# The last down projection in four tiles, two of them ahead of the last transposes

## The chip, the cores and the metric

The kernel runs on all 8 cores of one Trainium2 chip, one launch for the whole batch. Each core has five engines that run their own instruction streams and meet at semaphores: PE (TensorE, matmul), DVE (VectorE), ACT (ScalarE), POOL (GpSimd) and SP (SyncE, which here only issues transfers). The time is the device time of a launch in microseconds, which is that of the slowest core. Before the change it is 531.98 us, the median of three runs (531.86 to 532.34).

## The reference

Two transformer layers over x of shape (8, 512, 128). The first has softmax attention with 16 heads and a feed-forward part with 8 experts and a capacity; the second has attention with biases and a feed-forward part whose matmuls work on values that are rounded in blocks of 16 to a grid of 4-bit floats. Only the end of the second layer matters here:

```python
def fp4_linear(x, w):
    xq = fp4_quant_dequant(x)        # blocks of 16 along the last dim, scale = max/6
    wq = fp4_quant_dequant(w)
    return jnp.einsum('bsk,nk->bsn', xq, wq)
gate = fp4_linear(x, w_gate)         # 128 -> 352
y = fp4_linear(x, w_up)              # 128 -> 352
h = jax.nn.silu(gate) * y
return fp4_linear(h, w_down)         # 352 -> 128, added to x outside
```

## The kernel before

Each core runs the first attention over all eight sequences (its own first, so that the experts' capacity can be counted without talk between cores), then the experts and the second layer for its own sequence of 512 tokens. The tokens lie in four tiles of 128 (`NT = 4`), one token a partition; token and tile are interleaved so that a partition holds four consecutive tokens of the output.

The order of the work is written out by hand. `SCHEDULE` is a list of (step, piece, unit); each engine's block walks the same steps (`for step in STEPS`) and issues its own part of every piece in that order, so the list gives the order of every engine's queue. Waits on semaphores stand inside the pieces. The last unit (`LAST`) ends with the pieces of `GATED` (L116 to L126):

- `hid` 0 to 3 (DVE): the hidden values of a tile, 352 wide; `hmax`, `hscale`, `hrec`, `hlow` (DVE): maxima and scales, for two tiles at a time (index 0: tiles 0 and 1, index 1: tiles 2 and 3);
- `fqh`, `hmagic`, `fmh`: division by the scale, rounding, multiplication by the scale into `hq`. For tiles 0 and 1 `fqh` and `fmh` run on POOL, for tiles 2 and 3 on DVE (L315, L752 to L765). The last multiplications are one instruction a tile, L764;
- `hqT` 0 to 3: PE transposes a tile of hq (three transposes, padded to 384), ACT copies it to SBUF (L1071);
- `down` 0 and 1: PE multiplies by `wd_T` (L1328), three matmuls a tile, two tiles a piece; fp32 matmuls of this kind stand in the trace as two instructions each; DVE adds x3 (`x_after`) into `y_out` (L1619); SP stores two tiles a transfer (L839 to L844).

In PE's queue the steps 134 to 140 read hqT 0, hqT 1, hqT 2, hqT 3, down 0, down 1. `SOURCE` (L267) names the piece whose copy a PE piece waits for: down 0 waits for the copy of hqT 1, down 1 for that of hqT 3. PSUM banks are given out in turn by `banks()`, so every piece has its own bank and waits only for that bank's former reader.

Between its own pieces PE issues warming pieces (`WARM`, L138; `keep_warm`, L1102): matmuls of constants into `ps_pv` that nothing reads, each group behind a wait for a named event. The last group at step 133 is five such matmuls behind "hm1", the end of DVE's `hmagic` for tiles 2 and 3; it stands directly ahead of hqT 0. In the trace tiles are named by their tensor: `hq`, `hm` and `y_out` lie in `prob`, `hid` and `hqT` in `hidden`, and the PSUM banks are `ps_ring` and `ps_s`.

Of the kernel before, what the change touches and what calls it, by code (L numbers as in the profile page):

```python
# [6 lines left out]
P = 128  # L7
T, D = 512, 128
NT = T // P
# [3 lines left out]
E = 8  # L13
# [3 lines left out]
IC = IP // P  # L17
# [38 lines left out]
ALU = mybir.AluOpType  # L56
# [8 lines left out]
OWN, LAST = 0, CORES  # L65
# [41 lines left out]
         for t in range(NT) for a in range(2)}  # L107
# [14 lines left out]
    (119, ("up", 3)), (120, ("hrec", 0)), (121, ("hid", 2)), (122, ("hlow", 0)), (123, ("fqh", 0)), (124, ("hid", 3)),  # L122
    (125, ("hmax", 1)), (126, ("hmagic", 0)), (127, ("fmh", 0)), (128, ("hscale", 1)), (129, ("hrec", 1)),
    (130, ("hlow", 1)), (131, ("fqh", 1)), (132, ("hmagic", 1)), (133, ("fmh", 1)), (134, ("hqT", 0)),
    (135, ("hqT", 1)), (137, ("hqT", 2)), (138, ("hqT", 3)), (139, ("down", 0)), (140, ("down", 1)),
]  # L126


# [14 lines left out]
           (-32, ("warm", 8, "first_q")), (-29, ("warm", 6, "first_v")),  # L143
# [3 lines left out]
}  # L147


# [90 lines left out]
def banks():  # L240
# [3 lines left out]
    for step in STEPS:  # L244
# [5 lines left out]
        for piece, unit in AT_STEP[step]:  # L250
# [13 lines left out]
BANK = banks()  # L264


SOURCE = {("h", 0, 0): ("xgT",), ("y", 0, 0): ("h", E - 1, 1), ("silu", 0): ("xqT", 0), ("silu", 2): ("xqT", 1), ("down", 0): ("hqT", 1),  # L267
          ("down", 1): ("hqT", NT - 1), ("logits",): ("xT", 2)}


XN_READER, _last = {}, None
# [104 lines left out]
def two_layers(nc, x, wq0, wk0, wv0, wp0, bp0, wr, br, w1, b1, w2, b2,  # L376
               wq1, bq1, wk1, bk1, wv1, bv1, wo1, bo1, wg, wu, wd, earlier, out):
    with ExitStack() as ctx:
# [3 lines left out]
        def sem(name):  # L382
# [31 lines left out]
        wd_T = sb("wd_T", [P, IC, P])  # L414
# [35 lines left out]
        xgT = sb("xgT", [P, T])  # L450
        xn = sb("xn", [P, NT, D])
        xT = sb("xT", [P, T])
# [31 lines left out]
        silu2, hm, y_out, hq = (free[:, at:at + n * w].rearrange("p (n w) -> p n w", n=n)  # L484
                                for at, n, w in ((0, NT, I), (NT * I, NT, I), (2 * NT * I, NT, D),
                                                 (2 * NT * I + T, NT, IP)))
        hid, hqT = (hidden[:, at:at + n * w].rearrange("p (n w) -> p n w", n=n)
                    for at, n, w in ((0, NT, I), (NT * I, NT, IP)))
# [85 lines left out]
        stored = sem("stored")  # L574
# [43 lines left out]
        def wait_copied(engine, piece, unit):  # L618
            engine.wait_ge(copied[BANK[piece, unit]], fills(piece, unit))
# [5 lines left out]
        def wait_filled(engine, piece, unit):  # L625
            engine.wait_ge(filled[BANK[piece, unit]], fills(piece, unit))
# [143 lines left out]
        @block.sync  # L770
        def _(sp):
            for step in STEPS:
                for piece, unit in AT_STEP[step]:
                    kind, slot = piece[0], unit % 2
                    if kind == "load":
                        if unit > 0:

                            sp.wait_ge(xb_ready, unit)
                        sp.dma_start(x0[:, :, :], x[unit].rearrange("(p t) d -> p t d", t=NT)).then_inc(x_loaded, 16)
                        if unit == 0:  # L780
                            for dst, src in qkv_loads:
                                sp.dma_start(dst[:], src).then_inc(qkv_weights_in, 16)
                            sp.dma_start(bo[0][:], bp0.partition_broadcast(P)).then_inc(bo_in, 16)
                    if kind == "loads":
                        if piece[1] == 0:

                            sp.wait_ge(raw_zeroed, 1)
                        for dst, src in loads[piece[1]]:
                            sp.dma_start(dst, src).then_inc(weights_in[piece[1]], 16)
                    if kind == "biases":  # L790
                        for dst, src in bias_loads[4 * piece[1]:4 * piece[1] + 4]:
                            sp.dma_start(dst, src, allow_slow_non_contiguous=True).then_inc(biases_in, 16)
                    if kind == "raw":
                        for n, c, src in raw_loads:
                            sp.dma_start(raw[0:src.shape[0], n, P * c:P * (c + 1)], src).then_inc(raw_in, 16)
                        sp.dma_start(raw[:, 2, 0:I], wd).then_inc(raw_in, 16)
                    if kind == "zeros":

                        wait_filled(sp, ("turned", U - 1), unit - 2)
                        for g in range(G):  # L800
                            sp.dma_start(qkx[slot][NEG::8, 2 * g:2 * g + 2, 0, :], zeros[32 * g:32 * (g + 1), :])\
                              .then_inc(qk_rows[slot][g], 16)
                    if kind == "rows" and unit == LAST:
                        send_rows(sp, piece[1], unit, 0)
                    if kind == "rows" and unit < LAST:
                        g = piece[1]
                        if unit < 2 and g == 0:

                            sp.wait_ge(ones_rows[unit], 1)
                        if unit == 2 and g == 0:  # L810

                            sp.wait_ge(consts_ready, N_FIRST)
                        if unit >= 2 and g == 0:

                            wait_filled(sp, ("turned", U - 1), unit - 2)
                        if at := tile_at(step, 0):

                            sp.wait_ge(max_done, upto("pair", at[0], at[1] // PAIR))
                        of_group = slice(2 * g, 2 * g + 2)
                        source = slice(32 * g, 32 * (g + 1))  # L820
                        for n in FIRST_ROW_ORDER if unit == OWN else ROW_ORDER:

                            sp.wait_ge(parts_ready[0], 3 * unit + QPART[n] + 1)
                            sp.wait_ge(parts_ready[1], 3 * unit + KPART[n] + 1)
                            q_and_k = slice(QPART[n], 3 + KPART[n] + 1, 3 + KPART[n] - QPART[n])
                            sp.dma_start(qkx[slot][n::8, of_group, :, :], parts[source, q_and_k, :])\
                              .then_inc(qk_rows[slot][g], 16)
                        if unit >= 2:
                            sp.dma_start(qkx[slot][NEG::8, of_group, 0, :], zeros[source, :])\
                              .then_inc(qk_rows[slot][g], 16)  # L830
                    if kind == "neg":
                        g, hs = (piece[1] // 2, [piece[1] % 2]) if unit == LAST else (piece[1], range(2))


                        wait_copied(sp, piece, unit)
                        for h in hs:
                            of_heads = slice(32 * h, 32 * (h + 1))
                            sp.dma_start(qx[slot][NEG::16, 2 * g + h, :], negT[of_heads, :]).then_inc(neg_rows[h], 16)
            for a in range(2):  # L839

                wait_copied(sp, ("down", a), LAST)
                ts = slice(2 * a, 2 * a + 2)
                sp.dma_start(out.rearrange("(p t) d -> p t d", t=NT)[:, ts, :], y_out[:, ts, :]).then_inc(stored, 16)
            sp.wait_ge(stored, 2 * 16)  # L844


        @block.gpsimd
# [233 lines left out]
        def _(pe):  # L1081
            te = nc.tensor
# [41 lines left out]
            for step in STEPS:  # L1124
                at = tile_at(step, 0)
                if at and at[1] % PAIR == 0:
# [19 lines left out]
                    warm = 2 if unit == OWN and u < LAG else 1 if unit == LAST and u < LAST_LAG else 0  # L1146
                else:
                    scores, warm = [], 0
# [10 lines left out]
                for a in range(2):  # L1159

                    if turned:
# [3 lines left out]
                                  start=True, stop=True).then_inc(filled[bank], 1)  # L1165
                    if scores:
                        out, q, k = scores[1 - a]
                        last = te.matmul(out, q, k, start=True, stop=True)  # L1168
# [3 lines left out]
                for unit, b, cols in columns_at(step):  # L1172
# [10 lines left out]
                    for hh in range(HG):  # L1183
                        last = te.matmul(ps_pv[SQUARE * hh:SQUARE * (hh + 1), cols],  # L1184
                                         window(unit % 2, kt, HG * g + hh), prob[:, b % P_RING, hh, cols],
                                         start=(g % WITH == kt == cols.start == 0),
# [4 lines left out]
                for piece, unit in AT_STEP[step]:  # L1191
# [131 lines left out]
                            last = te.transpose(ps[:, P * c:P * (c + 1)], hq[:, t, P * c:P * (c + 1)], ident[:])  # L1323
                        last.then_inc(ps_filled, 1)
                    if kind == "down":
                        for n in range(2):
                            for c in range(IC):
                                last = te.matmul(ps[:, P * n:P * (n + 1)],  # L1328
                                                 hqT[:, 2 * piece[1] + n, P * c:P * (c + 1)], wd_T[:, c, :],
                                                 start=(c == 0), stop=(c == IC - 1))  # L1330
                        last.then_inc(ps_filled, 1)
                    if kind == "wT":
                        n = piece[1]
# [10 lines left out]
        def _(dve):  # L1344
            ve = nc.vector
# [31 lines left out]
            for step in STEPS:  # L1377
# [7 lines left out]
                for at, piece, unit in vector_reads_at(step):  # L1385
# [224 lines left out]
                    if kind == "hmagic":  # L1610

                        dve.wait_ge(hv_ready, a + 1)
                        magic_of(hm[:, ts, :], hid[:, ts, :]).then_inc(hm_ready, 1)
                    if kind == "down":
                        wait_filled(dve, piece, unit)
                        if piece[1] == 0:
                            wait_copied(dve, ("rest",), unit)
                        ts = slice(2 * piece[1], 2 * piece[1] + 2)
                        ve.tensor_tensor(y_out[:, ts, :], ps[:, 0:2 * D].rearrange("p (t d) -> p t d", t=2),  # L1619
                                         x3[:, ts, :], ALU.add).then_inc(ps_copied, 1)  # L1620
                    if kind == "wscale":

                        dve.wait_ge(raw_in, 16 * (len(raw_loads) + 1))
# [62 lines left out]
```

## Time and profile before

| what | us |
|---|---|
| median of three runs | 531.98 (531.86 to 532.34) |
| the profiled execution, its own time | 532.78 |
| its span on the slowest core (core 2) | 531.1 |
| spans of the eight cores | 527.2 to 531.1 |
| PE busy on core 2 | 477.9 (90%) |
| DVE busy | 451.3 (85%) |
| ACT busy | 354.7 (67%) |
| POOL busy | 194.5 (37%) |

The span is measured from the first to the last instruction of a core; what lies around it belongs to the launch. The mean granted clock of TensorE was 0.980 of full on core 2 and up to 0.994 on others. PE counts as busy while a matmul is in its pipeline, so the shares of busy time are upper bounds of its work. The shares are averages over attention, experts and the second layer; the stage that the change touches is the last 2% of the span.

### The profile page before, as it was taken

The page shows a single profiled execution, that of the slowest core. Times are in us where ns is not written, and L with a number is a line of the kernel's source. Part 1 is how long each engine was busy: PE and PEld are TensorE (multiplying, and loading weights), DVE is VectorE, ACT ScalarE, POOL GpSimd, SP SyncE. Part 2 cuts the span into 40 slices and gives each one's busy share as a digit, 9 for nine tenths or more (in the row PEclk, how much of TensorE's full clock was granted, in tenths as well). Part 3 has the DMA queues.
Part 4 walks back from the last instruction along what each step waited for, and adds up shares of the span by engine and source line. Part 5 has one row for each costly group of instructions (what it writes and reads, how often), then busy time and mean ns, then how long its engine had stood idle before and what let it go on. Part 6 is the DMA issues. An engine that isn't in the chain of part 4 may idle for free.

```text
span 531.1 us, 9866 instructions; the slowest of 8 cores (527.2 to 531.1 us)
## 1 busy us (share of the span) xinstructions
PE 477.9 (90%) x3178; PEld 156.3 (29%) x3178; DVE 451.3 (85%) x666; ACT 354.7 (67%) x739; POOL 194.5 (37%) x350
## 2 busy tenths in 40 slices
PE   7789999988999999999999999898887966888975
PEld 3122222222332232323223222321222731111533
DVE  5798999987999999999999989899979448884485
ACT  3038887877788878878887777688786121878221
POOL 5827135512643273164328225501145033111123
PEclk9799999999999999999999999999999899799999
DMA  1442320132032103202410320121000005000000
GB/s 40 99 81 80 82 44 21 34 75 46 3 76 45 36 11 77 65 6 70 91 36 7 82 48 22 31 62 44 2 6 9 1 5 116 1 4 3 0 2 20
DMA packets 25698, 21.00 MB, mean 40 GB/s; under 512 B 8296, under 2 KB 23216, under 8 KB 25648
## 3 DMA queue, kind: packets, MB, share of 16 engines
q1 hardware_dynamic: 24688, 19.59, 16.0%
q10 hardware_dynamic: 960, 0.79, 0.7%
q8 instruction: 26, 0.43, 0.4%
q14 instruction: 24, 0.20, 0.1%
HBM read 4.43 MB, written 0.26 MB: 9 GB/s over the span
## 4 chain that ended last, share of the span: by engine, by line
PE 61%; DVE 16%; issue 11%; ACT 6%; POOLq 3%; DMA 2%; POOL 1%; DVEq 0%; SPq 0%; ACTq 0%
PE ps_pv L1184 21%; PE ps_ring L1164 19%; DVE negmax L1383 7%; ACT prob L985 5%; PE ps_s L1168 5%; PE ps_ring L1248 4%; PE ps_ring L1295 2%; PE ps_ring L1237 2%; PE ps_ring L1257 2%; PE ps_ring L1099 2%; DVE stats L1402 1%; PE ps_ring L1206 1%; PE ps_ring L1305 1%; PE ps_pv L1105 1%; POOLq L683 1%
## 5 line engine op out<-in xcount | busy, mean ns | idle before, releaser
L1383 DVE TENSOR_REDUCE negmax<-ps_s 128x2 f32<-128x1024 f32 x288 | 344.9, 1212 | 31.6 <-PE ps_s L1168 26.3
L985 ACT ACTIVATE prob<-ps_ring 128x512 f32<-128x512 f32 x576 | 309.7, 604 | 66.2 <-PE ps_ring L1164 60.5
L1164 PE MATMUL ps_ring<-qkx 64*128 64x512 bf16 x576 | 190.0, 387 | 17.5 <-ACT prob L985 5.9
L1168 PE MATMUL ps_s<-qkx 64*128 64x512 bf16 x576 | 188.3, 390 | 5.6 <-DMA qkx<-parts 3.4
L1184 PE MATMUL ps_pv<-prob,vx 128*32 128x512 f32 (+1 forms) x1248 | 157.1, 579 | 3.7 <-ACT prob L985 1.3
L1164 PEld LDWEIGHTS ps_ring<-qkx 64*128 64x128 bf16 x576 | 42.4, 93 | 184.1 <-issue 86.0
L658 POOL TENSOR_TENSOR negparts<-negmax,one 128x16 bf16<-128x16 f32 (+1 forms) x40 | 10.1, 252 | 190.0 <-DVE negmax L1383 171.8
L1105 PE MATMUL ps_pv<-zeros,identb 128*128 128x512 bf16 x151 | 43.2, 412 | 12.8 <-POOL identb L855 2.6
L1168 PEld LDWEIGHTS ps_s<-qkx 64*128 64x128 bf16 x576 | 40.4, 93 | 14.6 <-DVE negmax L1383 6.5
L995 ACT ACTIVATE negT<-ps_ring 64x128 bf16<-64x128 bf16 (+1 forms) x38 | 10.2, 270 | 44.6 <-PE ps_ring L1206 44.6
L1184 PEld LDWEIGHTS ps_pv<-prob,vx 128*32 128x32 f32 x1248 | 25.5, 108 | 44.6 <-issue 28.8
L1105 PEld LDWEIGHTS ps_pv<-zeros,identb 128*128 128x128 bf16 x151 | 13.4, 101 | 34.6 <-issue 21.5
L1422 DVE STREAM_TRANSPOSE pv_turned<-ps_pv 128x512 f32<-128x512 f32 x18 | 12.7, 706 | 12.3 <-PE ps_pv L1184 12.3
L899 POOL TENSOR_SCALAR var_eps<-moments 128x4 f32<-128x4 f32 x17 | 4.0, 235 | 47.4 <-DVE moments L1409 47.3
L660 POOL TENSOR_TENSOR qk_rest<-qk_f,parts 128x512 f32<-128x512 f32 x15 | 17.3, 1156 | 7.6 <-ACT qk_f L1029 5.4
L901 POOL TENSOR_TENSOR rstd<-var_eps,power 128x4 f32<-128x4 f32 x17 | 17.6, 1033 | 2.5
L668 POOL TENSOR_TENSOR parts<-qk_rest,parts 128x512 bf16<-128x512 f32 x15 | 17.4, 1159 | 2.5 <-issue 2.5
L658 POOL TENSOR_TENSOR parts<-qk_f,one 128x512 bf16<-128x512 f32 x14 | 14.6, 1039 | 5.8 <-ACT prob L985 5.0
L696 POOL TENSOR_TENSOR xn<-xc,rstd 128x512 f32<-128x512 f32 x14 | 14.5, 1039 | 2.3 <-issue 0.5
L1206 PEld LDWEIGHTS ps_ring<-identb,negparts 128*128 128x128 bf16 x38 | 3.6, 96 | 34.9 <-issue 25.8
L1237 PE MATMUL ps_ring<-wo,oT 128*128 128x128 f32 x64 | 12.0, 318 | 0.4 <-DVE oT L1438 0.4
L1029 ACT ACTIVATE qk_f<-ps_ring 128x256 f32<-128x256 f32 x28 | 11.0, 393 | 1.6 <-PE ps_ring L1248 1.6
(241 smaller groups left out, 438.7 us busy)
## 6 DMA issues: line engine op xcount, KB each, us to landing
qkx<-parts SPq DMA_DIRECT2D x204, 64.0 KB, 2.0
x_before<-in_x SPq DMA_DIRECT2D x8, 256.0 KB, 2.9
qkx<-negT SPq DMA_DIRECT2D x72, 8.0 KB
w_sb<-in_w SPq DMA_DIRECT2D x2, 512.0 KB
qkx<-zeros SPq DMA_DIRECT2D x28, 32.0 KB, 1.9
qkx<-parts ACTq DMA_DIRECT2D x12, 64.0 KB, 2.2
out<-prob SPq DMA_DIRECT2D x2, 128.0 KB, 1.8
raw<-in_wd SPq DMA_DIRECT2D x1, 176.0 KB, 3.2
```

The costliest lines, as they stand in the source:

```text
L658: op.tensor_tensor(part(0), src, one[:].to_broadcast(list(src.shape)), ALU.mult).then_inc(done, 1)
L660: op.tensor_tensor(rest, src, part(0), ALU.subtract)
L668: op.tensor_tensor(part(2), rest, part(1), ALU.subtract).then_inc(done, 1)
L901: gp.tensor_tensor(rstd[:, n, :], var_eps[:, n, :], power[:], ALU.pow)\
L985: sc.activation(prob[:, b % P_RING, hh, :], ps_side[bank], ACT.Exp).then_inc(copied[bank], 1)
L1105: te.matmul(ps_pv[:], identb[:], zeros[:], start=True, stop=True)
L1164: te.matmul(ps_side[bank], kx[slot][rows, h2, P * kt:P * (kt + 1)], qx[slot][rows, h2, :], start=True, stop=True).then_inc(filled[bank], 1)
L1168: last = te.matmul(out, q, k, start=True, stop=True)
L1184: last = te.matmul(ps_pv[SQUARE * hh:SQUARE * (hh + 1), cols], window(unit % 2, kt, HG * g + hh), prob[:, b % P_RING, hh, cols], start=(g ...
L1237: last = te.matmul(ps[:, P * t:P * (t + 1)], oT[:, P * t:P * (t + 1)], wo[layer][:], start=True, stop=True)
L1248: te.matmul(ps[:, tokens_of(piece)], wqk[layer]["qk".index(kind)][:], xT[:, tokens_of(piece)], start=True, stop=True)\
L1383: ve.tensor_reduce(negmax[:, unit % 2, u + 1 - PAIR:u + 1], ps_s[pair_place(unit, u)][:], X, ALU.max, negate=True).then_inc(max_done, 1)
```

## The change

The piece `down` is one tile instead of two, so there are four. Down 0 and down 1 stand at step 136, after hqT 1 and ahead of hqT 2; down 2 and 3 stand at 139 and 140 after hqT 3. Each waits for the copy of its own tile alone. DVE adds each tile by itself, SP stores tiles 0 and 1 in one transfer and tiles 2 and 3 in one each. The five warming matmuls behind "hm1" are taken out.

```diff
-    (135, ("hqT", 1)), (137, ("hqT", 2)), (138, ("hqT", 3)), (139, ("down", 0)), (140, ("down", 1)),
+    (135, ("hqT", 1)), (136, ("down", 0)), (136, ("down", 1)), (137, ("hqT", 2)), (138, ("hqT", 3)), (139, ("down", 2)),
+    (140, ("down", 3)),
...
-           (130, ("warm", 5, "hrec1")), (131, ("warm", 5, "hv1")), (133, ("warm", 5, "hm1"))],
+           (130, ("warm", 5, "hrec1")), (131, ("warm", 5, "hv1"))],
...
-SOURCE = {..., ("down", 0): ("hqT", 1), ("down", 1): ("hqT", NT - 1), ("logits",): ("xT", 2)}
+SOURCE = {..., ("logits",): ("xT", 2)}
+SOURCE.update({("down", t): ("hqT", t) for t in range(NT)})
...
-            for a in range(2):
-                wait_copied(sp, ("down", a), LAST)
-                ts = slice(2 * a, 2 * a + 2)
+            for ts in (slice(0, 2), slice(2, 3), slice(3, 4)):
+                for t in range(ts.start, ts.stop):
+                    wait_copied(sp, ("down", t), LAST)
                 sp.dma_start(out.rearrange("(p t) d -> p t d", t=NT)[:, ts, :], y_out[:, ts, :]).then_inc(stored, 16)
-            sp.wait_ge(stored, 2 * 16)
+            sp.wait_ge(stored, 3 * 16)
...
                     if kind == "down":
-                        for n in range(2):
-                            for c in range(IC):
-                                last = te.matmul(ps[:, P * n:P * (n + 1)],
-                                                 hqT[:, 2 * piece[1] + n, P * c:P * (c + 1)], wd_T[:, c, :],
-                                                 start=(c == 0), stop=(c == IC - 1))
+                        t = piece[1]
+                        for c in range(IC):
+                            last = te.matmul(ps[:, 0:P], hqT[:, t, P * c:P * (c + 1)], wd_T[:, c, :],
+                                             start=(c == 0), stop=(c == IC - 1))
                         last.then_inc(ps_filled, 1)
...
                     if kind == "down":
+                        t = piece[1]
                         wait_filled(dve, piece, unit)
-                        if piece[1] == 0:
+                        if t == 0:
                             wait_copied(dve, ("rest",), unit)
-                        ts = slice(2 * piece[1], 2 * piece[1] + 2)
-                        ve.tensor_tensor(y_out[:, ts, :], ps[:, 0:2 * D].rearrange("p (t d) -> p t d", t=2),
-                                         x3[:, ts, :], ALU.add).then_inc(ps_copied, 1)
+                        ve.tensor_tensor(y_out[:, t, :], ps[:, 0:D], x3[:, t, :], ALU.add).then_inc(ps_copied, 1)
```

## Rows read from the trace of the kernel before

**Rows 1.** Spans and mean granted clock of the cores, the two longest.

```profile
core 2: 531.1 us, clock 0.980
core 5: 529.2 us, clock 0.987
```

**Rows 2.** The chain that ended last, its end: start us, us, what.

```profile
524.70 0.95 PE ps_s L1323 x6
525.65 2.69 PE ps_s L1328 x24
528.37 0.42 DVE prob L1619
```

**Rows 3.** Timeline from 528.0, SP's issue of the second store.

```profile
528.82 0.34 SPq L843 DMA_DIRECT2D out<-prob  x1
```

**Rows 4.** DMA issues: count, KB each, median us from issue to landing.

```profile
qkx<-parts SPq DMA_DIRECT2D x204, 64.0 KB, 2.0
...
qkx<-zeros SPq DMA_DIRECT2D x28, 32.0 KB, 1.9
...
out<-prob SPq DMA_DIRECT2D x2, 128.0 KB, 1.8
```

**Rows 5.** Timeline from 521.0: start us, us, engine, line, operation, names, shapes, count, [idle before].

```profile
520.22 1.91 POOL L764 TENSOR_TENSOR prob<-hidden,hscale 128x352 f32<-128x352 f32 x2
...
521.63 1.24 PE L1105 MATMUL ps_pv<-zeros,identb 128*128 128x512 bf16 x5 [1.60 <-DVE prob L1370]
...
522.71 0.82 PE L1323 MATMUL ps_ring<-ident,prob 128*128 128x128 f32 x6
...
523.24 0.87 ACT L1071 ACTIVATE hidden<-ps_ring 128x384 f32<-128x384 f32 x2 [11.47 <-PE ps_ring L1323]
523.92 0.96 DVE L764 TENSOR_TENSOR prob<-hidden,hscale 128x352 f32<-128x352 f32 x2
...
524.70 0.95 PE L1323 MATMUL ps_s<-ident,prob 128*128 128x128 f32 x6 [1.17 <-DVE prob L764]
525.25 0.93 ACT L1071 ACTIVATE hidden<-ps_s 128x384 f32<-128x384 f32 x2 [1.14 <-PE ps_s L1323]
...
525.49 2.84 PE L1328 MATMUL ps_s<-wd_T,hidden 128*128 128x128 f32 x24
```

**Rows 6.** Timeline, an earlier copy on ACT and the matmul that waited for it.

```profile
508.63 0.38 ACT L1000 ACTIVATE xT<-ps_s 128x256 f32<-128x256 f32 x1 [0.26 <-PE ps_s L1099]
...
509.16 2.01 PE L1314 MATMUL ps_s<-wgu_T,xT 128*128 128x352 f32 x6 [0.56 <-ACT xT L1000]
```

**Rows 7.** DVE's groups, shapes apart: count, busy us, mean ns, idle before.

```profile
L764 DVE TENSOR_TENSOR prob<-hidden,hscale 128x352 f32<-128x352 f32 x2 | 1.0, 524 | 0.1
...
L1619 DVE TENSOR_TENSOR prob<-ps_s,x_after 128x256 f32<-128x256 f32 x2 | 0.8, 424 | 3.1 <-PE ps_s L1328 3.1
...
L1537 DVE SCALAR_TENSOR_TENSOR routed<-ps_ring,gate,routed 128x128 f32<-128x128 f32 x3 | 1.1, 351 | 0.3
```

**Rows 8.** Windows of the tail: length; PE, PEld, DVE, ACT, POOL busy; PEclk, DMA, GB/s.

```profile
515.00:518.00 3.00, 1.30 (x7) 0.48 (x6) 2.76 (x6) 0.00 (x0) 2.00 (x2) 1.00 0.00 0
518.00:521.50 3.50, 2.03 (x10) 0.71 (x8) 3.38 (x3) 0.00 (x0) 3.36 (x3) 1.00 0.00 0
521.50:524.00 2.50, 1.89 (x11) 1.14 (x11) 2.27 (x3) 0.76 (x2) 0.63 (x1) 1.00 0.00 0
```

**Rows 9.** Windows around two earlier falls of the granted clock, same columns.

```profile
452.00:459.00 7.00, 6.53 (x30) 1.22 (x29) 5.66 (x5) 5.12 (x11) 0.80 (x4) 0.52 0.01 1
...
485.00:489.70 4.70, 3.06 (x22) 0.81 (x21) 0.00 (x0) 4.56 (x11) 0.20 (x1) 1.00 0.01 2
489.70:493.10 3.40, 3.40 (x28) 0.88 (x28) 0.00 (x0) 1.99 (x4) 0.00 (x0) 0.51 0.00 0
```

**Rows 10.** One form of matmul, from 489.8 to 493.1 and from 494.0 to 500.0.

```profile
L1184 PE MATMUL ps_pv<-prob,vx 128*32 128x256 f32 x24 | 3.0, 627 | 0.1
...
L1184 PE MATMUL ps_pv<-prob,vx 128*32 128x256 f32 x36 | 2.3, 382 | 0.2 <-ACT prob L985 0.2
```

More of the change, by code:

```diff
@@ L264 @@
 BANK = banks()
-SOURCE = {("h", 0, 0): ("xgT",), ("y", 0, 0): ("h", E - 1, 1), ("silu", 0): ("xqT", 0), ("silu", 2): ("xqT", 1), ("down", 0): ("hqT", 1),
-          ("down", 1): ("hqT", NT - 1), ("logits",): ("xT", 2)}
+SOURCE = {("h", 0, 0): ("xgT",), ("y", 0, 0): ("h", E - 1, 1), ("silu", 0): ("xqT", 0), ("silu", 2): ("xqT", 1), ("logits",): ("xT", 2)}
+SOURCE.update({("down", t): ("hqT", t) for t in range(NT)})
 XN_READER, _last = {}, None
```

## The prediction

> **What bounds the kernel now.** I read the cores first. Core 2 ends last, at 531.1 us against 529.2 for the next one, and the time of a launch is that of the core that ends last [rows 1]. On that core I then read the chain that ended last, from its end. The change touches only the last ten microseconds, so shares of the whole span say nothing here. The last links are six transposes of hqT from 524.70, the 24 matmul instructions of the down projection up to 528.34, and one add of 0.42 us up to 528.79 [rows 2]. The store follows: SP issues it at 528.82 and it lands some 1.8 us after that [rows 3, 4]. So the tail is one row of dependences: quantized hidden tile, transpose on PE, copy on ACT, matmul on PE, add on DVE, store.
>
> The timeline shows what the order of pieces leaves unused [rows 5]. POOL finishes hq of tiles 0 and 1 in two instructions, 520.22 to 522.13. PE doesn't take tile 0 when it is there: it runs five warming matmuls from 521.63, and the transposes of tiles 0 and 1 begin at 522.71. Their copies are done at 524.11. Nothing uses them yet, because PE's queue holds hqT 2 and hqT 3 ahead of the first down piece, and hq of tile 2 comes from DVE only at about 524.40. Between 523.53 and 524.70 PE idles with half of the down projection's inputs at hand. All four tiles' down matmuls (2.84 us) then stand behind the last transposes, and the last two tiles wait until the first two are through.
>
> **The change part by part.**
>
> Down of tiles 0 and 1 moves ahead of hqT 2. Down is 24 matmul instructions in 2.84 us, so 0.71 us a tile [rows 5]. Two tiles' worth, 1.42 us, leaves the row behind hqT 3, if it fits before 524.70. POOL's two instructions, at half of 1.91 us each, end at about 521.2 and 522.1. From DVE's first L764 (half of 0.96 us after 523.92, so 524.40) to PE's first transpose at 524.70 were 0.30 us, and I use that delay for POOL too. Then hqT 0 starts at 521.5 and hqT 1 at 522.4. Six transposes took 0.82 us, one alone about 0.27, so they start 0.11 us apart and three take 0.49. A copy is about 0.45 us, and PE starts 0.15 us after a copy's end (the copy 508.63 to 509.01, the matmul at 509.16) [rows 5, 6]. Down 0 follows hqT 1 directly and runs to about 523.5. hqT 1 is copied at about 523.4, down 1 runs from 523.6 to 524.4, and PE is free some 0.3 us before hq of tile 2 arrives. That is the whole cover. DVE's work on tiles 2 and 3 hides both pieces, and each tenth by which down 1 is later than 524.7 costs a tenth.
>
> The five warming matmuls at "hm1" go (1.24 us, PE). They hide nothing and hold up only hqT 0 and 1. Alone their removal is worth nothing at the end, since PE waited 1.17 us for DVE before hqT 2. But hqT 0 needs their place: with them it would begin at 522.7 as now, and down 1 would end at 525.3 or so.
>
> The end of the row. hqT 2 and hqT 3 stay at 524.70 to 525.65, their copies at 525.25 to 526.18. So the first copy ends at about 525.72. Down 2 now waits for that copy alone and starts 0.15 us later, at 525.87. Before, down 0 started at 525.49 and all 24 instructions followed. One instruction is 0.112 us behind the other ((2.84 - 0.27)/23), so twelve take 11 x 0.112 + 0.27 = 1.50 us and end at 527.37, against 528.33 now. That is 0.96 us less. Down 3 needs the copy of 526.18 and its turn on PE is at 526.54, so that wait costs nothing.
>
> The adds. Each is now 128x128. The trace has none of this form. The same operation took 0.424 us at 256 columns and 0.524 at 352 [rows 7], 1.04 ns a column, which gives 0.29 at 128. The gated add of the same size, another operation, took 0.351 and is the upper end [rows 7]. I take 0.29 because it is the same instruction, so the last add is 0.13 us shorter (0.07 at the other end). Adds 0 and 1 stand on DVE behind L764 of tile 3, which ends at 524.88, and run to about 525.5, long before down 2 is ready at 526.7.
>
> The store. Three transfers take the place of two. SP waits for down 0 and 1 first (about 525.5), then down 2 (add over at about 527.0), then down 3. Behind each wait only the later stores are queued. An issue takes 0.34 us [rows 3], the last two are 0.7 us apart, so the third doesn't queue. It moves 64 KB where the last one moved 128 KB. The rows price size badly: 1.8 us for 128 KB to memory, 2.0 for 64 KB and 1.9 for 32 KB between buffers [rows 4]. Halving is worth 0.1 between the last two, so I take 0.1. The ends are -0.2 (it lands as the 64 KB row does, at 2.0) and +0.2. The Trainium skill, DMA: Bandwidth & Descriptors, section "Anatomy of one DMA", puts nearly all of a transfer's time into a fixed part of some 2 us, mostly the confirmation from memory, with bytes at 436 GB/s on top; its fit is for the gpsimd path. By it 64 KB less would be 0.15 us, an estimate, and the sum 1.24 in place of 1.19. The 1.8 us of the store is below its fixed part.
>
> The sum: 0.96 + 0.13 + 0.10 = 1.19 us, and 0.83 to 1.4 with the ends of the unknown terms and 0.1 us of slack for PE's start. The profiled execution took 532.78 us, of which core 2's span is 531.1 and 1.7 lies around it. That would become 531.6. The shown runs' median is 531.98, 0.8 below the profiled one, with the same tail, so the same 1.2 comes off: 530.8. All cores have this tail, so it comes off whichever core is last. Nothing before step 133 is moved.
>
> **The rivals.**
>
> *The clock.* The granted clock was 1.00 all through the tail, with the warming pieces in: PE was busy 1.30 of 3.0 us, then 2.03 of 3.5, then 1.89 of 2.5 [rows 8]. Without the last piece PE is idle from 520.0 to 521.5, then has about 2.3 us of work in the three microseconds to 524.5. That is no thinner than 515 to 518, where the clock held. On the other side the trace has stretches that look busier and lost the clock: 3.06 of 4.7 us busy, then 0.51, the lower level of 1.2 GHz, for 3.4 us; and a fall from 452 to 459 [rows 9]. At that level matmuls of one form took 627 ns against 382 [rows 10], and back to back they run at half speed. The Trainium skill, TensorE: Matmul & The Clock Gate, section "Why this matters for your kernels", warns against idle gaps between bursts because the clock then falls back. It speaks against removing the piece, and the two groups leave it open.
>
> If it falls at about 523.5 and is back after some 3.4 us, down 1 ends about 0.3 us too late for hqT 2, hqT 2's three transposes take 0.3 more, and about half of down 2 and 3 up to 527 doubles, some 0.4. Of 1.2 us about 0.2 is left: 531.8. Chance 0.17.
>
> If it falls there and stays down to the end, as from 452 to 459, all of down 2 and 3 doubles. That is +1.35 for twelve instructions, with 0.3 for hqT 2 and 0.5 for a later down 1 and a later copy. 2.15 against a gain of 1.19 is 1.0 us slower than before: 533.0. This is the slower side. It decides where the core that ends last loses the clock between about 522 and 524.5 and gets nothing back before 527. A core that is two microseconds ahead may lose it freely. Chance 0.08.
>
> *The store takes it back.* Were the last, smaller transfer to land like the 64 KB row, or the three to follow one another on the queue, the gain is 0.96 + 0.13 - 0.2 = 0.9: 531.1. For it: the rows show hardly any gain from size. Against: stores before were 1.3 us apart and both landed in 1.7 to 1.8. Chance 0.10.
>
> **How the numbers follow.** Forecast (the clock holds, 530.8, with its own spread of 530.5 to 531.2): 0.65. A difference of 0.2%, 1.06 us or 530.92, is about what can be told from none. The forecast lies just past it, at 0.22%, so some 0.46 of its 0.65 counts as faster and 0.19 as the same. The store (0.10) and the short fall of the clock (0.17) are the same too: 0.46 in all. Slower 0.08. The range goes from 530.3 (the sum's far end and the scatter of the runs, 531.86 to 532.34) to 532.1, and leaves out the long fall and the edges of the others, about 0.15.
>
> **What would show it.** In the changed kernel's timeline: hqT 0 begins about 0.3 us after POOL's first L764; down 0 and 1 end before hqT 2 begins; hqT 2 still waits for DVE's L764 and not for PE; down 2 begins 0.15 us after the first late copy; from PE's hqT 2 to the last add's end 3.0 us in place of 4.1. DVE's add takes 0.29. If hqT 2 waits for PE, the cover was too short. If the matmuls of down are 0.22 us apart, the clock fell. If the last store takes 2 us or more from issue to landing, the third rival holds. I am wrong altogether if the core that ends last has the shorter tail and the launch is no shorter, since then something outside these steps sets it.

## The result and the profile after

The changed kernel takes 531.66 us (median) where the kernel before, run beside it, takes 532.74: a ratio of 0.998 (95% interval 0.9973 to 0.9988), or 1.1 us less. The forecast was 1.19 us less, a ratio of 0.9978. The median of before had been 531.98 in the three runs shown ahead of the prediction: it moves by most of a microsecond between sets of runs, so the difference between kernels that were run side by side is the figure to compare. A few launches of either kernel are some per cent longer, with a lower granted clock on one die or both; the ratios leave them out.

The profiled execution of the changed kernel took 531.98 us against 532.78. Its spans, to be read beside [rows 1]:

```profile
core 5: 530.2 us, clock 0.981
core 6: 528.0 us, clock 0.984
```

The chain that ended last, core 5, its end (start us, us, what), to be read beside [rows 2]:

```profile
524.38 0.54 DVE prob L765
524.92 0.24 issue
525.16 0.53 PE ps_s L1324 x3
525.70 0.02 issue
525.72 0.50 ACT hidden L1072
526.22 0.14 issue
526.35 1.59 PE ps_ring L1329 x12
527.94 0.02 issue
527.97 0.29 DVE prob L1619
```

The chain now goes through the copy of tile 2 on ACT, which was beside the chain before, and holds 12 instructions of the down projection where it held 24. The timeline of the same core, to be read beside [rows 5]:

```profile
520.68 1.91 POOL L765 TENSOR_TENSOR prob<-hidden,hscale 128x352 f32<-128x352 f32 x2
...
521.67 0.52 PE L1324 MATMUL ps_ring<-ident,prob 128*128 128x128 f32 x3 [1.18 <-issue]
...
522.70 0.52 PE L1324 MATMUL ps_ring<-ident,prob 128*128 128x128 f32 x3 [0.51 <-issue]
...
523.05 1.74 PE L1329 MATMUL ps_s<-wd_T,hidden 128*128 128x128 f32 x12
...
524.38 0.96 DVE L765 TENSOR_TENSOR prob<-hidden,hscale 128x352 f32<-128x352 f32 x2
...
525.16 0.99 PE L1324 MATMUL ps_s<-ident,prob 128*128 128x128 f32 x6 [0.37 <-DVE prob L765]
...
525.72 0.96 ACT L1072 ACTIVATE hidden<-ps_s 128x384 f32<-128x384 f32 x2 [1.98 <-PE ps_s L1324]
...
526.35 1.58 PE L1329 MATMUL ps_ring<-wd_T,hidden 128*128 128x128 f32 x12 [0.20 <-ACT hidden L1072]
```

Down 0 and 1 run from 523.05 to 524.79 and PE still waits 0.37 us for DVE before hqT 2. That wait is what is left of the cover, so the cover held. The adds and the stores (DVE's groups by shape, to be read beside [rows 7], and the DMA issues, beside [rows 4]):

```profile
L1619 DVE TENSOR_TENSOR prob<-ps_ring,x_after 128x128 f32<-128x128 f32 x2 | 0.6, 292 | 1.9 <-PE ps_ring L1329 1.9
```

```profile
out<-prob SPq DMA_DIRECT2D x1, 128.0 KB, 1.7
out<-prob SPq DMA_DIRECT2D x2, 64.0 KB, 1.6
```

**A measure that one execution gives.** The cores of one launch differ by more than the change is worth, and those that lost the clock for longer well before the end tend to end later: in the kernel before, core 4 with a mean granted clock of 0.994 ends at 527.2 us and core 2 with 0.980 at 531.1. So I read the *tail* of each core: from the start of DVE's first hq multiplication of tile 2 (523.92 in [rows 5], 524.38 above) to the end of that core's span. The change touches pieces that PE runs ahead of this start, but nothing that DVE waits for: on every core of every kernel in this text that multiplication starts 25.4 us (25.375 to 25.391) after the end of DVE's last stream transpose. The tail is 7.01 to 7.14 us on the eight cores before and 5.84 to 5.86 after. Core by core that is 1.16 to 1.18 less on five cores, and 1.25 to 1.30 on the three whose last store took 0.06 to 0.12 us longer before than that of the others.

The windows of the tail after (length; PE, PEld, DVE, ACT, POOL busy; PEclk, DMA, GB/s), to be read beside [rows 8]:

```profile
518.10:520.60 2.50, 2.32 (x10) 0.90 (x10) 2.45 (x2) 0.00 (x0) 2.42 (x1) 1.00 0.00 0
520.60:523.10 2.50, 0.92 (x7) 0.74 (x8) 2.33 (x3) 0.49 (x1) 1.91 (x2) 1.00 0.00 0
523.10:525.10 2.00, 1.69 (x14) 1.33 (x12) 1.85 (x4) 0.49 (x1) 0.00 (x0) 1.00 0.00 0
525.10:528.00 2.90, 2.56 (x18) 2.04 (x18) 0.97 (x5) 0.96 (x2) 0.00 (x0) 1.00 0.13 45
```

The granted clock stayed at 1.00, the 2.4 GHz level, without the warming group. Why it did is what the experiments had to tell.

### The profile page after: what moved, and what is told of

It reads as the page before. It is cut to its first block, busy times and chain, and to the rows that moved or that the text cites. A ratio compares the mean times of both kernels' runs of the same rounds, so it can differ in the third digit from the quotient of the medians.

```text
span 530.2 us, 9861 instructions; the slowest of 8 cores (526.4 to 530.2 us)
## 1 busy us (share of the span) xinstructions
PE 476.0 (90%) x3173; PEld 155.8 (29%) x3173; DVE 451.5 (85%) x668; ACT 354.8 (67%) x739; POOL 194.6 (37%) x350
## 4 chain that ended last, share of the span: by engine, by line
PE 61%; DVE 15%; issue 11%; ACT 6%; POOLq 3%; DMA 2%; POOL 1%; DVEq 0%; SPq 0%; ACTq 0%
PE ps_pv L1185 21%; PE ps_ring L1165 19%; DVE negmax L1383 7%; ACT prob L986 5%; PE ps_s L1169 5%; PE ps_ring L1249 4%; PE ps_ring L1296 2%; PE ps_ring L1238 2%; PE ps_ring L1258 2%; PE ps_ring L1100 2%; DVE stats L1402 1%; PE ps_pv L1106 1%; PE ps_ring L1207 1%; PE ps_ring L1306 1%; POOLq L684 1%
## 5 line engine op out<-in xcount | busy, mean ns | idle before, releaser
L1106 PE MATMUL ps_pv<-zeros,identb 128*128 128x512 bf16 x146 | 40.8, 404 | 11.2 <-POOL identb L856 2.6
```

The costliest lines, as they stand in the source:

```text
L1106: te.matmul(ps_pv[:], identb[:], zeros[:], start=True, stop=True)
```

## The experiments

My theory: the tail is a row of dependences, and the gain is 0.96 us of matmul taken off it, 0.13 of add and some of the store; the warming group only stood in the way. The rivals: the clock, which the group may have held up; and the store. In each run all parts of the computation are done. Tails are given over the eight cores of one profiled execution, or of two where the table says so.

| kernel | tail, us | clock in the tail |
|---|---|---|
| before | 7.01 to 7.14 | 1.00 |
| warming group out, nothing else | 8.40 to 9.72 | falls on all 8 cores |
| tiles and three stores, not moved, group out | 8.05 to 9.38 | falls on all 8 |
| the same, group in | 6.71 to 6.79 | 1.00 |
| moved, pieces of two tiles, group out | 6.64 to 6.66; 8.14 and 8.18 | falls on 2 |
| after (first and second run) | 5.84 to 5.86; 5.84 to 5.93 | 1.00 |
| after, group in | 6.40 to 6.44 | 1.00 |
| after, two stores | 6.06 to 6.08 | 1.00 |
| after, two more warming groups out | 6.19 to 7.16 | falls on all 8, earlier |
| after, copy shared (first and second run) | 5.60 to 5.65; 5.61 to 5.64 | 1.00 |
| the same, last store on two queues | 6.15 to 6.23 | 1.00 |

**The warming group alone.**

```diff
-           (130, ("warm", 5, "hrec1")), (131, ("warm", 5, "hv1")), (133, ("warm", 5, "hm1"))],
+           (130, ("warm", 5, "hrec1")), (131, ("warm", 5, "hv1"))],
```

> The kernel before with the last five warming matmuls taken out and nothing else. My theory: the transposes of tiles 0 and 1 come 1.2 us earlier and nobody uses them, the tail stays 7.03 us on every core with the granted clock at 1.00 up to the last matmul. Rival, the clock: on some cores the granted clock falls to 0.5 between the warming group before and the last matmuls, the matmuls of down are 0.22 us apart there and the tail is 8 to 9 us on those cores.

The rival was right, on all eight cores. Core 1, windows and then PE's groups by form from 523 to 530:

```profile
515.00:519.00 4.00, 2.32 (x10) 0.90 (x10) 3.84 (x4) 0.00 (x0) 3.77 (x2) 1.00 0.00 0
519.00:522.50 3.50, 1.04 (x6) 0.62 (x6) 3.26 (x4) 0.98 (x2) 1.91 (x2) 1.00 0.00 0
522.50:529.30 6.80, 5.76 (x27) 5.79 (x28) 1.57 (x4) 0.98 (x2) 0.00 (x0) 0.50 0.05 16
```

```profile
L1328 PE MATMUL ps_s<-wd_T,hidden 128*128 128x128 f32 x24 | 5.0, 401 | 0.0
L1323 PE MATMUL ps_s<-ident,prob 128*128 128x128 f32 x6 | 1.5, 426 | 2.0 <-DVE prob L764 2.0
```

With six transposes alone between 519.0 and 522.5 the granted clock drops to 0.50, 1.2 GHz. The instructions of down follow each other after 0.213 us in place of 0.112, and 24 of them take 5.0 us in place of 2.84. The tail grows by 1.4 to 2.6 us, core by core. So the group that I called worthless at the end was worth that much in the kernel before. The Trainium skill, TensorE: Matmul & The Clock Gate, section "Why this matters for your kernels", warns against idle gaps between bursts. This run agrees with it in direction only: the clock fell, but the gaps between PE's bursts on core 1, from 515 to the first late transposes, were 1.70, 1.18, 0.51 and 1.95 us, all shorter than those that the page names.

**Tiles without the move.**

```diff
-    (135, ("hqT", 1)), (136, ("down", 0)), (136, ("down", 1)), (137, ("hqT", 2)), (138, ("hqT", 3)), (139, ("down", 2)),
+    (135, ("hqT", 1)), (137, ("hqT", 2)), (138, ("hqT", 3)), (139, ("down", 0)), (139, ("down", 1)), (139, ("down", 2)),
```

> The changed kernel with all four down pieces behind the transposes of tile 3, so tiles of 128 and three stores without the move. My theory: the 24 matmul instructions stand behind the last transposes as before and end where they ended; only the add (0.42 to 0.29 us) and the last store (128 to 64 KB, 0.17 us less from issue to the end) shorten. Tail 6.7 us against 7.03 before and 5.86 after. Rival, that a smaller store lands no sooner: 6.9. Rival, that the tile size does most: 6.0.

All three were wrong: 8.05 to 9.38 us, with the clock down on every core. Core 0 from 523 to 528:

```profile
523.00:528.00 5.00, 5.00 (x24) 5.00 (x25) 0.63 (x3) 0.98 (x2) 0.00 (x0) 0.50 0.00 0
```

This kernel differs from the changed one in the place of two pieces only. With down 0 and 1 ahead of hqT 2 the clock holds in the tail up to the last matmul on all cores of the changed kernel and of its variants below that keep that order and the earlier groups and leave this group out: 48 cores in six profiled executions. With the same matmuls behind hqT 3 it falls on all eight. So the moved matmuls do the warming group's work. That is shown, and it was in no part of my sum.

To get the price of the tile size without the clock, the same kernel with the group back in:

```diff
-           (130, ("warm", 5, "hrec1")), (131, ("warm", 5, "hv1"))],
+           (130, ("warm", 5, "hrec1")), (131, ("warm", 5, "hv1")), (133, ("warm", 5, "hm1"))],
```

> The kernel with tiles of 128 and three stores, all down pieces behind the transposes of tile 3, and the last five warming matmuls put back. My theory now: what cost 1.3 to 2.3 us in the same kernel without the warming group is the clock alone, so with it the granted clock stays at 1.00 to the last matmul on all cores and the tail is the 6.7 us that the smaller add and store give. Rival, that small pieces in that order cost something by themselves: 7.5 us or more with the clock at 1.00.

It came at 6.71 to 6.79 us. The clock, here on core 1 from 521 to 529, stayed up:

```profile
521.00:529.00 8.00, 5.53 (x41) 4.42 (x41) 4.23 (x8) 1.83 (x4) 0.46 (x1) 1.00 0.08 28
```

The smaller add and the smaller store are worth some 0.3 us together, 0.13 and 0.17 by their parts, and the smaller pieces cost nothing that shows.

**The move without tiles.** (The group is out, as in the first diff; `SOURCE` as before, so that down 0 waits for the copy of hqT 1.)

```diff
-    (135, ("hqT", 1)), (137, ("hqT", 2)), (138, ("hqT", 3)), (139, ("down", 0)), (140, ("down", 1)),
+    (135, ("hqT", 1)), (136, ("down", 0)), (137, ("hqT", 2)), (138, ("hqT", 3)), (140, ("down", 1)),
```

> The kernel before with the down projection of tiles 0 and 1 moved ahead of the transposes of tiles 2 and 3 and the last five warming matmuls taken out; still pieces of two tiles, still two stores. I read the tail from the start of DVE's hq multiplication of tile 2 to the end of the span: 7.03 us on most cores before, 5.86 after the whole change. My theory: the second piece now waits for the copy of hqT 3, its twelve instructions start 0.15 us after it and the long add and the long store stay. Tail 6.5 us, about 0.5 shorter than before. Rival, that the order alone does it and the tile size is nothing: 5.9 to 6.0. Rival, that only the tile size does it: 7.0.

Six cores have 6.64 to 6.66, 0.15 more than I expected. The timeline of one of them, core 1, shows why:

```profile
522.51 1.58 PE L1328 MATMUL ps_s<-wd_T,hidden 128*128 128x128 f32 x12 [0.67 <-ACT hidden L1071]
...
523.01 0.96 DVE L764 TENSOR_TENSOR prob<-hidden,hscale 128x352 f32<-128x352 f32 x2
...
523.92 0.82 PE L1323 MATMUL ps_s<-ident,prob 128*128 128x128 f32 x6
...
525.47 1.58 PE L1328 MATMUL ps_s<-wd_T,hidden 128*128 128x128 f32 x12 [0.72 <-ACT hidden L1071]
```

The piece of two tiles waits for the copy of hqT 1, PE idles 0.67 us, and hqT 2 begins 0.91 us after DVE's start in place of 0.78: the cover is overrun by 0.13. At the other end the second piece idles 0.72 us for the copy of tile 3. In the changed kernel, with tiles, both gaps are shorter or gone: down 0 stands behind hqT 1 without one and down 2 waits 0.20 us. On the two other cores, 0 and 7, the clock fell just after the first piece began. Their order of work is that of the six, and no run shows why it fell on these two. Core 7, which ends last, shows what it costs:

```profile
523.86 2.50 PE L1328 MATMUL ps_s<-wd_T,hidden 128*128 128x128 f32 x12 [0.67 <-ACT hidden L1071]
...
526.15 1.49 PE L1323 MATMUL ps_s<-ident,prob 128*128 128x128 f32 x6
```

Twelve instructions take 2.50 us in place of 1.58, hqT 2 begins a microsecond late, and the tail is 8.14.

**The warming group back in the changed kernel** (the edit that put it back into the kernel with tiles, now on the changed kernel).

> The changed kernel with the five warming matmuls of the last group put back ahead of hqT 0. My theory: the transposes of tiles 0 and 1 start 1.2 us later, down 0 and 1 end about 0.5 us after hq of tile 2 is there, and the transposes of tile 2 wait for PE and not for DVE. Tail 6.4 us against 5.86. Rival, that the removal is worth nothing even here because DVE hides it all: 5.86.

As expected: 6.40 to 6.44. PE's rows on core 0:

```profile
524.61 1.58 PE L1329 MATMUL ps_s<-wd_T,hidden 128*128 128x128 f32 x12 [0.34 <-ACT hidden L1072]
...
526.03 0.82 PE L1324 MATMUL ps_s<-ident,prob 128*128 128x128 f32 x6
```

The transposes of tile 2 have no idle time ahead of them: they wait for PE. So taking the group out costs 1.4 to 2.6 us in the kernel before, and gains 0.54 to 0.59 us once the matmuls have moved.

**The size of the last store.**

```diff
-            for ts in (slice(0, 2), slice(2, 3), slice(3, 4)):
+            for ts in (slice(0, 2), slice(2, 4)):
```

> The changed kernel with tiles 2 and 3 stored in one transfer of 128 KB behind the last add. My theory: the last transfer's size costs what the traces of before and after differ by from its issue to the end of the span (2.12 and 1.95 us on most cores): tail 6.03 us against 5.86. Rival, that the size is nothing and the difference of before and after lies elsewhere: 5.86.

6.06 to 6.08 us, 0.22 more than after. From the last issue to the end of the span are 2.12 to 2.13 us with 128 KB, as on five cores before, and 1.94 to 1.96 with 64 KB. The other 0.04 lies between the last add's end and the start of the issue: some 0.07 us in place of 0.03. The estimate from the Trainium skill, DMA: Bandwidth & Descriptors, section "Anatomy of one DMA", was 0.15 us for the size; the 0.17 to 0.18 here is near it, on SP's queue, while the page's fit is for the gpsimd path.

**Two more warming groups out of the changed kernel.**

```diff
-           (130, ("warm", 5, "hrec1")), (131, ("warm", 5, "hv1"))],
+           ],
```

> The changed kernel without the two warming groups of five at hrec1 and hv1 too, so that PE idles for some 5.5 us before hqT 0. My theory: here the granted clock falls to half ahead of the last transposes on most or all cores, down 0 and 1 no longer fit before hq of tile 2, the instructions of down 2 and 3 are 0.22 us apart: tail 7.5 to 8.2 us, the launch 1.5 to 2.5 us longer than the changed kernel. Rival, that the warming does nothing for this tail: tail 5.86 and the time of the changed kernel.

The clock fell on every core, but earlier and for a stretch that ended in the tail. Core 6, windows, and PE's rows:

```profile
513.00:520.50 7.50, 2.57 (x11) 0.83 (x10) 7.10 (x11) 0.00 (x0) 5.49 (x4) 1.00 0.00 0
520.50:527.50 7.00, 5.86 (x25) 5.13 (x26) 4.81 (x8) 1.74 (x4) 1.88 (x2) 0.52 0.04 15
527.50:531.00 3.50, 1.51 (x12) 1.31 (x11) 0.58 (x2) 0.22 (x1) 0.00 (x0) 0.98 0.15 46
```

```profile
523.15 2.77 PE L1328 MATMUL ps_s<-wd_T,hidden 128*128 128x128 f32 x12
525.71 1.49 PE L1323 MATMUL ps_s<-ident,prob 128*128 128x128 f32 x6
527.23 1.78 PE L1328 MATMUL ps_ring<-wd_T,hidden 128*128 128x128 f32 x12
```

On this core down 0 and 1 and the transposes run at half speed, and most of down 2 and 3 has the full clock again. I had expected it to stay down to the last matmul and the tail to be 7.5 to 8.2. On this core and core 5 the clock fell at 520.8 and 520.6, and their tails are 7.16 and 7.13; on the six others it fell earlier, between 514.7 and 517.2, was back by the late transposes or soon after, and the tails are 6.19 to 6.62. The launch, 531.66 us with a ratio of 0.9983 (0.9972 to 0.9995) to the kernel before, can't be told from the changed kernel's, and the 0.3 to 1.3 us that the tails show don't appear in it. The profiled execution, 533.07, was one of the two longest of ten (531.02 to 533.09). Nothing that DVE does in the 25.4 us ahead of the tail is shorter without those groups, so that doesn't pay for them; whether it is scatter stays open.

**What is late next: the copy of tile 2.** In the chain after, PE waits for ACT between hqT 2 and down 2. Here the three transposes of tile 2 go to three PSUM banks, ACT copies the first and third (its lines and the new semaphores are not shown), DVE the second, and each matmul waits for its own.

```diff
+                        if t == 2:
+                            wait_copied(pe, ("hqT", 1), unit)
+                            wait_copied(pe, ("hqT", 0), unit)
+                            for c in range(IC):
+                                te.transpose(ps_side[bank_of_chunk(c)][:, 0:P], hq[:, t, P * c:P * (c + 1)], ident[:])\
+                                  .then_inc(hq_turned, 1)
+                            continue
...
+                            if t == 2:
+                                pe.wait_ge((hq_first, hq_second, hq_third)[c], 1)
...
+                        if t == 0:
+                            dve.wait_ge(hq_turned, 2)
+                            ve.tensor_copy(hqT[:, 2, P:2 * P], ps_side[bank_of_chunk(1)][:, 0:P]).then_inc(hq_second, 1)
```

> The changed kernel with the three transposes of tile 2 in three PSUM banks, the first and the third copied by ACT and the second by DVE, each matmul of down 2 waiting for its own third. My theory, that after the change the copy of tile 2 is what down 2 waits for: down 2 follows the transposes of tile 3 without a gap, some 0.35 us earlier, down 3 waits a little for the copy of its tile, tail 5.6 us against 5.86. Rival, that PE's own work sets the end and the copy is hidden: 5.86.

5.60 to 5.65 us, as expected. Core 0:

```profile
525.68 0.52 PE L1340 MATMUL ps_s<-ident,prob 128*128 128x128 f32 x3
...
526.03 1.74 PE L1347 MATMUL ps_ring<-wd_T,hidden 128*128 128x128 f32 x12
```

Down 2 follows hqT 3 without a gap. Timed beside the changed kernel:

> The changed kernel with the transposes of tile 2 in three PSUM banks and its copy shared between ACT and DVE, timed. My theory: the tail stays 5.62 us, 0.24 less than the changed kernel; the launch is 0.05% shorter than it, which its interval may not show, and 0.2 to 0.3% shorter than the kernel before. Rival, that the shorter tail is lost where cores wait for nothing else: the launch is as long as the kernel before.

> The changed kernel once more, beside the next one. My theory: tail 5.86 us on every core with the granted clock at 1.00 until the last matmul; time 0.15 to 0.3% below the kernel before. Rival: on some core the clock falls in the tail as in the kernels that lack either the moved pieces or the warming group, and the tail there is over 7 us.

The changed kernel: 531.64 us, ratio 0.9984 (0.9969 to 0.9999), tails 5.84 to 5.93. With the shared copy: 531.59, ratio 0.9985 (0.9971 to 0.9998), tails 5.61 to 5.64. Both are shorter than the kernel before, by intervals that just leave out 1. The 0.2 to 0.3 us between the two are in every tail and are too small for these times.

**The last store on two queues.** The same, and tile 3 stored by SP (64 partitions, not shown) and ACT (64 partitions) at once.

```diff
+            wait_copied(act, ("down", 3), LAST)
+            act.dma_start(out.rearrange("(p t) d -> p t d", t=NT)[P // 2:P, 3:4, :], y_out[P // 2:P, 3:4, :])\
+               .then_inc(stored, 16)
```

> The same, and the last tile stored in two halves of 64 partitions, one issued by SP and one by ACT. My theory: half the packets land a little sooner, by 0.05 to 0.1 us as from 128 to 64 KB it was 0.17; tail 5.5 us, 0.35 less than the changed kernel, a launch about 0.07% shorter than it, and 0.27% shorter than the kernel before. Rival, that a second queue's issue on ACT is later or that the fixed part of a store is all that is left: 5.6 or more.

6.15 to 6.23 us where I expected 5.5: 0.5 to 0.6 worse than with one store, so the rival held; 532.33 us, ratio 0.999 (0.9979 to 1.0002). ACT's issue on core 3, timeline:

```profile
528.51 0.58 ACTq L1088 DMA_DIRECT2D out<-prob  x1
```

and the DMA issues of that core:

```profile
out<-prob SPq DMA_DIRECT2D x1, 64.0 KB, 1.6
...
out<-prob SPq DMA_DIRECT2D x1, 32.0 KB, 1.8
out<-prob ACTq DMA_DIRECT2D x1, 32.0 KB, 2.1
```

Each of the two issues takes nearly 0.6 us in place of 0.34 [rows 3], and half the bytes land later than all of them did. Whether the second queue does that, or the cut into halves of 64 partitions, is not shown, since neither was run alone. The longer issue at least needs no second queue: in the same trace SP's issues of `qkx<-zeros` (32 KB, from 32 partitions, long before ACT issues anything) take 0.57 us too, and land after 1.9.

## Why the prediction was right, and where not

**The end of the row.** Right in its path: the copy ends at 526.22 and down 2 begins 0.14 us later, where I had 0.15. Mis-sized by some 0.1: twelve instructions take 1.59 us by the chain against 1.50 in my sum, because the first is followed by the second after 0.18 us and not 0.11, and the first copy takes 0.50 where I had 0.47. From hqT 2 to the last matmul are 527.94 - 525.16 = 2.78 us against the 2.67 that I worked out. So 0.96 was too much: from DVE's start to the last matmul's end are 4.41 us before and 3.54 after, 0.87 less.

**The adds.** Right: 0.29 us, and the end moved by 0.13.

**The store.** Right in direction, under-priced: 0.17 and not 0.10, inside the ends that I gave. Together 0.87 + 0.13 + 0.17 = 1.17 us, which is the tail's difference on most cores. That it lies beside the forecast's 1.19 is partly luck: one term was 0.09 too large and another 0.07 too small.

**The cover.** Right: PE waited 0.37 us for DVE where I had some 0.3. One step in it was off without harm: hqT 0 begins 0.10 us after POOL's first instruction ends (521.57), not the 0.30 that I took over from DVE. The group had to go for the cover: with it the tail is 0.54 to 0.59 us longer, and hqT 2 begins 0.58 us later, as the 525.3 that I gave for down 1's end against 524.70 says.

**The group itself.** Wrong: "They hide nothing", "Alone their removal is worth nothing at the end". In the kernel before it held the clock, and without it the tail is 1.4 to 2.6 us longer. I compared the stretch without the group with that from 515 to 518 [rows 8] for the change as a whole, and never for the removal alone. With the removal alone six transposes are all that is left between 519.0 and 522.5, and the clock falls. The stretch that I compared with was no safe measure either. The same work stands there in all these kernels, and at its end the clock fell on 10 of the 96 cores in the twelve profiled executions that keep the two groups that follow it: on core 1 in the second run with the shared copy, which is some 2 us ahead of core 2 in [rows 8], it was 0.50 from 515.8 to 519.2.

**The rivals.** The clock did not fall in the changed kernel: 16 cores in two profiled executions have it at 1.00 up to the last matmul. I gave a fall 0.25, and the argument for the rest was thin: rows 8 and 9 left it open, and what decides is the moved work, which I had priced for its place on the path alone. So the condition of the forecast came true for a reason that the prediction doesn't have, and as far as the prediction goes that was luck. The slower side that I worked out, 533.0 or 1.0 us more, did not come here; the removal without the move shows such a fall, at 1.4 to 2.6 us more in the tail. The store's rival fell: the last transfer landed after 1.6 us where the larger one took 1.7 to 1.8, and the three don't queue.

**The number.** 1.1 us less by the times, 1.17 by the tails, 1.19 by the forecast. It came within the range. The ratio lies at the mark of 0.2%, with its interval on both sides, and the forecast had put as much chance on the one side as on the other, 0.46 each.

## What to carry to other kernels

Work that is moved into a gap of PE can take over what warming matmuls did there, as it did here, and the two edits must be judged together: taken alone, the removal cost more than the whole change gained. A warming group that stands ahead of useful work in PE's queue has a price once that work has a consumer, so ask of each what it delays and which stretch it keeps busy. For a change of a microsecond on eight cores, read the tail on every core between two events that the change doesn't touch, since the launch time scatters by more than that. A thin stretch in which the clock held once, on one core, is no proof that it holds in another: look at all cores and at several executions.

## What the runs showed of the hardware that I had not expected

One small store, cut into halves of 64 partitions on two queues, landed later than it did whole: issues of 0.56 to 0.59 us in place of 0.34, and 2.47 to 2.56 us from the issue to the end of the span in place of 1.93 to 1.99. Which of the two, the cut or the second queue, costs how much is open. The place of the twelve matmul instructions of tiles 0 and 1 decided the granted clock of the last microseconds. With the last warming group out and the two before it in, it fell on no core of 48 with them ahead of hqT 2 as tiles, on two of eight with them there as one piece that waits for the copy, and on all eight with them behind hqT 3.
